# Entry of the second convolution placed between the count products of the passes around it, with its scale bounded from the weights

**Profiler page.** The page is one execution under the profiler, slowest core; times in us unless marked ns, Lnnn a source line. Parts: engine busy times, 40 slices in busy tenths (PEclk is TensorE's granted clock), DMA queues, the critical chain, the costliest instruction groups (busy, mean ns, idle before and its releaser), DMA issues.

```text
span 3053.6 us, 39654 instructions
## 1 busy us (share of the span) xinstructions
PE 2275.3 (75%) x14187; PEld 1775.8 (58%) x14187; DVE 1314.2 (43%) x2799; ACT 375.8 (12%) x789; POOL 888.4 (29%) x638
## 2 busy tenths in 40 slices
PE   1033100069779999999988977999899995999997
PEld 1022100046557776778763456888688884788886
DVE  7899999954431111111127743113311667111111
ACT  0011000000015000004002202000210000222221
POOL 4888888878800000000011300000100001233332
PEclk6566555579989999999998969999999996999998
DMA  9943333398550999950460000444234434566665
GB/s 338 339 67 48 42 55 48 35 310 249 137 192 0 181 260 218 261 172 0 137 192 0 0 1 11 150 145 148 83 119 150 138 103 128 162 194 208 185 191 170
DMA packets 287137, 425.19 MB, mean 139 GB/s; under 512 B 165698, under 2 KB 222553, under 8 KB 286975
## 3 DMA queue, kind: packets, MB, share of 16 engines
q1 hardware_dynamic: 104895, 295.72, 29.9%
q10 hardware_dynamic: 109760, 108.33, 13.1%
q0 software_dynamic: 72400, 20.04, 7.8%
HBM read 306.57 MB, written 100.17 MB: 133 GB/s over the span
## 4 chain that ended last, share of the span: by engine, by line
PE 59%; POOL 16%; DVE 10%; issue 7%; DMA 5%; ACT 2%; DVEq 0%; ACTq 0%; SPq 0%; POOLq 0%
PE ps L1762 16%; PE ps L2008 8%; PE ps L2009 8%; POOL at_counts L552 8%; POOL odd_counts L552 7%; PE ps L2088 6%; PE ps L1780 4%; PE ps L1694 4%; PE ps L2079 4%; DMA x_sum<-harena 2%; PE ps L1951 2%; PE ps L1848 2%; DMA xrows<-odd_counts 1%; PE ps L1977 1%; DMA harena<-xn_rows,harena 1%
## 5 line engine op out<-in xcount | busy, mean ns | idle before, releaser
L2008 PE MATMUL ps<-harena,ring 128*128 128x257 f16 x2500 | 556.7, 275 | 3.7 <-DVE harena L1361 2.7
L2009 PE MATMUL ps<-harena,ring 128*128 128x256 f16 x2500 | 556.4, 274 | 0.0
L1762 PE MATMUL ps<-ring,harena 128*128 128x320 f16 (+1 forms) x4000 | 539.2, 297 | 1.4 <-ACT tarena L713 0.8
L1762 PEld LDWEIGHTS ps<-ring,harena 128*128 128x128 f16 x4000 | 391.9, 98 | 144.6 <-issue 3.1
L1056 DVE SCALAR_TENSOR_TENSOR late<-ring,ps 128x1024 f16<-128x1024 f32 x312 | 378.9, 1275 | 12.3 <-DMA ring<-key_rows 10.1
L552 POOL DMA_INDIRECT at_counts<-harena x208 | 330.7, 1590 | 110.0 <-issue 104.0
L552 POOL DMA_INDIRECT odd_counts<-harena x208 | 328.7, 1580 | 63.7 <-issue 61.8
L2008 PEld LDWEIGHTS ps<-harena,ring 128*128 128x128 f16 x2500 | 243.7, 97 | 43.2 <-DVE harena L1427 3.8
L2009 PEld LDWEIGHTS ps<-harena,ring 128*128 128x128 f16 x2500 | 243.2, 97 | 33.0
L1786 PE MATMUL ps<-ident,sc 128*1 128x128 f32 x8 | 2.1, 365 | 288.5 <-DVE sc L1004 288.5
L2088 PE MATMUL ps<-ring,harena 128*128 128x256 f32 x896 | 202.2, 384 | 7.8 <-ACT harena L902 6.6
(11 more groups left out here) (382 smaller groups left out, 2620.1 us busy)
## 6 DMA issues: line engine op xcount, KB each, us to landing
ring<-at_counts SPq DMA_DIRECT2D x150, 800.0 KB, 4.5
ring<-L_ffn_W SPq DMA_DIRECT2D x64, 1024.0 KB, 5.5
ring<-ad_counts SPq DMA_DIRECT2D x50, 800.0 KB, 4.2
ring<-key_rows SPq DMA_DIRECT2D x52, 512.0 KB, 3.8
at_counts<-tarena ACTq DMA_DIRECT2D x5, 4000.0 KB, 15.0
odd_counts<-tarena ACTq DMA_DIRECT2D x5, 4000.0 KB, 27.2
xrows<-odd_counts SPq DMA_DIRECT2D x25, 800.0 KB, 8.3
at_counts<-ring ACTq DMA_DIRECT2D x25, 800.0 KB, 7.5
```

Source lines behind the costliest of these rows:

```text
L1762: ins = M(ps[:, 2 * f + h, 0:c], part[:, t, (2 * k + f) * P:(2 * k + f + 1) * P], chunk[q][:, s, h * HB:h * HB + c], start=(t == 0 and par ...
L2008: M(ps[:, i, 0:F + 1], lhs, hh[:, t, 0:F + 1], start=(t == 0), stop=False)
L2009: ins = M(ps[:, i, 0:F], lhs, hl[:, t, :], start=False, stop=(t == T - 1))
```

**Old kernel.**

| | us |
|---|---|
| median of 3 executions | 3054.23 (3053.55 to 3055.42) |
| the profiled execution, its own time | 3055.43 |
| its span in the profile | 3053.6 |
| TensorE busy, share of the span | 2275.3, 75% |
| VectorE busy | 1314.2, 43% |
| ScalarE busy | 375.8, 12% |
| GpSimd busy | 888.4, 29% |

**Task.**

```python
def _hconv(x, W, b, src, dst, n):
    xt = x @ W
    ones = jnp.ones(src.shape, xt.dtype)
    D = jax.ops.segment_sum(ones, src, num_segments=n)
    B = jax.ops.segment_sum(ones, dst, num_segments=n)
    Dinv = jnp.where(D > 0, 1.0 / D, 0.0)
    Binv = jnp.where(B > 0, 1.0 / B, 0.0)
    m = jax.ops.segment_sum(xt[src], dst, num_segments=n) * Binv[:, None]
    out = jax.ops.segment_sum(m[dst], src, num_segments=n) * Dinv[:, None]
    return out + b
...
h = _prelu(_hconv(x, W1, b1, src, dst, n), a)
h = _hconv(h, W2, b2, src, dst, n) + x
return _prelu(h, a)
...
x = x + _L1_gnn_ref(_layernorm(x, axis=-1), edge_index, ...)
```

**Change tried.** The rows of a hidden block are written straight to the tile that TensorE turns. Their entry is worked off within the next block of count products: after every second run of five pairs, from the fifth run on, TensorE does one tile's product and the next tile's transposes. Blocks 0 to 3 are entered in blocks 1 to 4 of pass 1, and block 4 in the first block of pass 2. The transposes go to bank 5 and the products to banks 6 and 7. The scale of the second entry is no longer taken from the hidden rows: in the attention stage the column norms of both weight matrices, the bias and the slope of the activation give a bound, and both entries' scales come from one chain on VectorE. GpSimd's copies of the hidden rows, the maxima over them and the scale chains through TensorE go.

```diff
         def scale_of(k):
-            return sc[:, 4:7] if k == 2 else sc[:, 0:3]
+            return sc[:, 4:7] if k in (2, 4) else sc[:, 0:3]
...
+        def turn_out(k, i):
+            return ps[:, i % 2, 0:F] if k == 0 else ps[:, 5, 0:F]
+
+        def product_out(k, i):
+            return ps[:, 2 + i % 2, 0:F] if k == 0 else ps[:, 6 + i % 2, 0:F]
...
-            rows, tps = conv[0:2]
-            pool.wait_ge(c_h, NB)
-            with pool.Fori(0, NB) as b:
-                for i in range(BT):
-                    pool.wait_ge(tps, b * BT + (T + i + 1))
-                    pool.nop(nofuse=True)
-                    nc.gpsimd.tensor_copy(urow[:, i:i + 1, :], rows2[:, bass.ds(b * BT + i, 1), :]).then_inc(rows, 1)
...
-            wait(c_sum, 2)
-            nc.scalar.activation(wnorm, ps[:, 7, 200:202], ACT.Sqrt, scale=float(F)).then_inc(c_norm, 1)
+            wait(c_square, 4)
+            nc.scalar.activation(wnorm, wsquare, ACT.Sqrt, scale=float(F)).then_inc(c_norm, 1)
...
+            _, c_tps, c_tcp, c_xps, c_high, _ = conv
+
+            def conv_copy(t, i, k):
+                wait(c_tps, t + (k * T + BT + 1))
+                nc.scalar.activation(feat[:, 0:2, i * P:(i + 1) * P], turn_out(k, i).rearrange("p (f c) -> p f c", f=2), ACT.Copy).then_inc(c_tcp, 1)
+
+            def conv_high(t, i, k):
+                wait(c_xps, t + (k * T + 1))
+                nc.scalar.activation(conv_halves[0][0][:, bass.ds(t, 1), 0:F], product_out(k, i).unsqueeze(1), ACT.Copy, scale=scale_of(3 + k)[:, 0:1]).then_inc(c_high, 1)
+
+            def second_entry(t0):
+
+                for i in range(BT + 1):
+                    if i >= 1:
+                        conv_high(t0 + (i - 1), i - 1, 1)
+                    if i < BT:
+                        conv_copy(t0 + i, i, 1)
...
+            with act.Fori(1, NB) as b:
+                second_entry(b * BT - BT)
+            second_entry(T - BT)
+            edge_high(2)
...
             for k in range(2):
-                V.scalar_tensor_tensor(out=late[:, 1024:1536], in0=wr[:, 1024 + k * 512:1536 + k * 512], scalar=1.0, in1=wr[:, 1024 + k * 512:1536 + k * 512],
-                                       op0=ALU.mult, op1=ALU.mult, accum_out=wsquare[:, k:k + 1]).then_inc(c_square, 1)
-                dve.wait_ge(c_square, k + 2)
+                matrix = wr[:, 1024 + k * 512:1536 + k * 512]
+                V.tensor_tensor(squares[k], matrix, matrix, ALU.mult).then_inc(c_square, 1)
+            o.mark(V.tensor_reduce(bound[:, 1:2], bconv[0], AX.X, ALU.max, apply_absolute_value=True))
+            step(V.scalar_tensor_tensor(out=steepest, in0=slope, scalar=-1.0, in1=slope, op0=ALU.mult, op1=ALU.max))
+            o.mark(V.tensor_scalar(steepest, steepest, 1.0, None, ALU.max))
             dve.wait_ge(f_pe, 2)
...
+            dve.wait_ge(c_sum, 2)
+            V.tensor_reduce(wsquare, ps[:, 4, :].rearrange("p (k c) -> p k c", k=2), AX.X, ALU.max).then_inc(c_square, 1)
...
             dve.wait_ge(c_norm, 2)
-            step(V.tensor_copy(amax[:, 0:1], wnorm[:, 0:1]))
-            V.tensor_reduce(scale_of(3)[:, 2:3], amax[:, 0:1], AX.X, ALU.max).then_inc(sc_col, 1)
+            o.mark(V.tensor_copy(bound[:, 0:1], wnorm[:, 0:1]))
+            step(V.tensor_tensor(bound[:, 1:2], bound[:, 1:2], wnorm[:, 0:1], ALU.add))
+            step(V.tensor_scalar(bound[:, 1:2], bound[:, 1:2], steepest, wnorm[:, 1:2], ALU.mult, ALU.mult))
+            step(V.tensor_scalar(bound, bound, 1e-30, None, ALU.max))
+            step(V.tensor_scalar(bound.bitcast(i32), bound.bitcast(i32), 0x7F800000, None, ALU.bitwise_and))
+            step(V.tensor_scalar(two_scales[:, :, 1], bound, 2.0 ** -13, None, ALU.mult))
+            V.reciprocal(two_scales[:, :, 0], two_scales[:, :, 1]).then_inc(sc_ready, 1)
...
-            scale_power(3)
             V.memset(conv_halves[0][0][:, :, F:F + 2], 1.0).then_inc(c_ones, 1)
             dve.wait_ge(f_bias, 1)
-            scale_back(3)
...
-                    step(V.tensor_scalar(r, r, sc[:, 1:2], None, ALU.mult))
-                    V.scalar_tensor_tensor(out=zrows[:, i, :], in0=ps[:, i, 0:F], scalar=r, in1=bconv[0] if c == 1 else urows[:, i, :],
+                    step(V.tensor_scalar(r, r, scale_of(3 + c // 2)[:, 1:2], None, ALU.mult))
+                    V.scalar_tensor_tensor(out=zrows_of[c][:, i, :], in0=ps[:, i, 0:F], scalar=r, in1=bconv[0] if c == 1 else urows[:, i, :],
                                            op0=ALU.mult, op1=ALU.add).then_inc(c_read, 1)
...
-            for c in range(4):
-                if c == 2:
-                    o.settle()
-                    step(V.tensor_scalar(amax[:, :], amax[:, :], wnorm[:, 1:2], None, ALU.mult))
-                    half_scale(4, T)
-                    dve.wait_ge(sc_ready, 4)
-                    three_stages(dve.Fori(1, NB), nothing, nothing, conv_low(1))
...
-                    else:
-                        edge_means(b, c)
-                        step(V.tensor_scalar(negrows, zrows, 0.0, slope, ALU.min, ALU.mult))
-                        V.scalar_tensor_tensor(out=rows2[:, blk, :], in0=zrows, scalar=0.0, in1=negrows, op0=ALU.max, op1=ALU.add).then_inc(c_h, 1)
-                        dve.wait_ge(c_h, b + 1)
-                        o.mark(V.tensor_reduce(amax[:, blk], rows2[:, blk, :], AX.X, ALU.max, apply_absolute_value=True))
...
+            def hidden_block(b):
+
+                edge_means(b, 1)
+                step(V.tensor_scalar(negrows_of[1], zrows_of[1], 0.0, slope, ALU.min, ALU.mult))
+                V.scalar_tensor_tensor(out=urow, in0=zrows_of[1], scalar=0.0, in1=negrows_of[1], op0=ALU.max, op1=ALU.add).then_inc(c_h, 1)
+
+            def second_entry(t0):
+                for i in range(BT):
+                    conv_low(t0 + i, i, 1)
+
+            edges_out(0)
+            hidden_block(0)
+            with o.loop_from(1, NB, 3 * BT + 1) as b:
+                second_entry(b * BT - BT)
+                hidden_block(b)
+            second_entry(T - BT)
+            edges_out(2)
...
-            pe.wait_ge(c_square, 3)
-            M(ps[:, 7, 200:202], ones[:, :], wsquare, start=True, stop=True).then_inc(c_sum, 1)
...
+            pe.wait_ge(c_square, 3)
+            for k in range(2):
+                for d in range(2):
+                    ins = M(ps[:, 4, k * F:(k + 1) * F], ones[:, :], squares[k][:, d * F:(d + 1) * F], start=(d == 0), stop=(d == 1))
+            ins.then_inc(c_sum, 1)
...
+            def conv_turn(t, i, k):
+                pe.wait_ge(c_tcp, t + (k * T + (1 if k == 1 else 2 - before(i))))
+                for f in range(2):
+                    ins = nc.tensor.transpose(turn_out(k, i)[:, f * P:(f + 1) * P], urow[:, i, f * P:(f + 1) * P], ident[:, :])
+                ins.then_inc(c_tps, 1)
+
+            def conv_product(t, i, k):
+                pe.wait_ge(c_tcp, t + (k * T + 2))
+                pe.wait_ge(c_low, t + (k * T + 2 - before(i)))
+                for d in range(2):
+                    ins = M(product_out(k, i), feat[:, d, i * P:(i + 1) * P], wconv[k][:, d, :], start=(d == 0), stop=(d == 1))
+                ins.then_inc(c_xps, 1)
...
+            def second_entry(b, t0):
+
+                def between(n):
+                    if n == BT - 1:
+                        pe.wait_ge(c_h, b + 1)
+                    i = (n - (BT - 1)) // 2
+                    if n >= BT - 1 and (n - (BT - 1)) % 2 == 0 and i <= BT:
+                        if i >= 1:
+                            conv_product(t0 + (i - 1), i - 1, 1)
+                        if i < BT:
+                            conv_turn(t0 + i, i, 1)
+                return between
...
+            def conv_sums(b, c, between=nothing_between):
...
+                    if c == 2 and isinstance(b, int):
+                        pe.wait_ge(c_low, T + (q * BT + BT + 1))
...
+                    for n, (s, i) in enumerate(sorted(order, key=lambda si: si[1]) if q in (0, NB - 1) else order):
...
-                    ins.then_inc(chunk_used[q], 1)
...
+                        if n == BT * BT - 1:
+                            ins.then_inc(chunk_used[q], 1)
+                        if n % BT == BT - 1:
+                            between(q * BT + n // BT)
+
+            with pe.Fori(0, NB) as b:
+                conv_sums(b, 0)
+            conv_sums(0, 1)
+            with pe.Fori(1, NB) as b:
+                conv_sums(b, 1, second_entry(b - 1, b * BT - BT))
+            conv_sums(0, 2, second_entry(NB - 1, T - BT))
+            with pe.Fori(1, NB) as b:
+                conv_sums(b, 2)
```

More of the change, by code:

```diff
@@ L248, in build @@
         wnorm = late[:, 532:534]
+        bound = late[:, 534:536]
+        steepest = late[:, 536:537]
+        squares = [late[:, 1024 + k * 512:1536 + k * 512] for k in range(2)]
+        two_scales = sc[:, :].rearrange("p (k c) -> p k c", k=2)
+        zrows_of = {3: zrows, 1: runs(tarena[:, T * F:T * F + BT * F], a=BT)}
```

(93 more changed lines are left out.)

**Outcome.** The edit saved 0.71% of the run time.

| | before | after |
|---|---|---|
| median of 5 executions | 3055.42 us | 3035.05 us |
| lowest and highest | 3053.55 to 3065.41 | 3030.20 to 3040.42 |
| ratio, 95% interval | | 0.9929 (0.9906 to 0.9951) |
| span of the profiled execution | 3053.6 | 3030.9 |
| TensorE busy, share of the span | 2275.3, 75% | 2267.3, 75% |

The kernel became faster by 0.7%, some 20 us.

A forecast was written before the change was run, and what follows sets the result against it. It took TensorE to bound the four count passes, but not the gap between passes 1 and 2. The gap's 50.4 us less 29.5 us of entry work takes 20.9 us off, giving 3033.3 us, between 3027 and 3041.

The forecast's parts named there:

- The gap, in which the count products stand still or run slowly between passes 1 and 2: Between passes 1 and 2: 48.6 us for the second convolution's entry plus 1.8 us lost in slow count products, worth 50.4 us.
- The entry's TensorE work, 27.0 us: Second entry: two transposes and four product instructions for each of 25 tiles, 1.08 us a tile, remain and lengthen the passes.
- 0.1 us a tile for switching between fp32 and fp16 products: Entry inside the passes: 0.1 us a tile added for switching product kinds, bringing the entry's added cost to 29.5 us.
- The hidden block is there in time: Block entry: hidden rows ready 3.7 us after their pass ends, first transpose after 5.5 us of count products, so no wait.
- ScalarE's copy fits into the distance: Between a tile's transposes and product: ten pairs of count products, 2.2 us, against one copy on ScalarE.
- the way to a slower kernel that was named: Inside the pass, 25 tiles each make TensorE wait 1.33 us: 60.3 us against 50.4, 3064 us; slower with chance 0.03.
- The scale: Ahead of the second entry: the change takes away the maximum and scale chain, counted within the 50.4 us gap.
- The attention stage, taken as nothing: Attention stage: the bound removes one scale chain and adds small VectorE steps, taken as nothing.

**Why the prediction was right.**

The main cause of the measured gain is that TensorE no longer stands still between passes 1 and 2. The entry of the second convolution stood there with its own chain through ScalarE and VectorE; worked off between the count products, it costs only its own TensorE time. The stretch from VectorE's last read of the sums of pass 1 to its first read of those of pass 2 fell from 73.50 to 28.46 us, less by 45.0, and 21.7 us of entry work came into pass 1: 23.3 us saved. With the other stretches the profiled span fell by 22.7 us. The forecast was 3033.3 us, 20.9 less than before; measured were 3035.05, by the medians 20.4 less. The mechanism and its two large terms held; that the gain by the medians comes within 0.5 us of the forecast one is luck, since executions of one kernel spread over 10 us and a term of 2.5 us was wrong.

- *The gap, in which the count products stand still or run slowly between passes 1 and 2, is worth 50.4 us.* This held. The stretch shrank by 45.0 us though the first block of pass 2 now holds 5.4 us of entry work, together 50.4. By what ended them, they were 3.7 us of tail until the hidden rows were there, 4.1 us of maximum and scale chain until the first transposes at 2181.36, 40.8 us of entry, and 1.8 us of slow count products after it.
- *The entry's TensorE work, 27.0 us, stays and lengthens the passes.* It does, and at that price: a block of pass 1 grew from 27.41 to 32.84 us, 1.09 a tile, where the sum of a tile's instructions in the chain is 1.08. With each product computed twice a block grew by another 4.31 us, against 4.35 of added instructions. The rest of the entry's 40.8 us, 13.8, is gone. TensorE was idle for 8.1 of it, waiting for ScalarE and VectorE; the other 5.7 went where the pipeline emptied at each wait and to a granted clock of 0.79 in the first 8.7 us, in shares that no run separates.
- *0.1 us a tile for switching between fp32 and fp16 products.* No row stood behind this term, and it was too large: the steps follow each other in the chain at 0.22, 0.11 and 0.86 us without anything between, so it measured 0.0 and its 2.5 us weren't lost. It is the one term of the sum that was mis-sized, and it moved the forecast by less than the spread of the executions.
- *The hidden block is there in time, and ScalarE's copy fits into the distance.* Both held: no wait of TensorE stands in a block of pass 1, and the chain goes from product to product. With each tile's product right behind its transposes TensorE waited 0.53 us a tile for the copy and lost 0.80, a block took 36.83 us, and 19.7 us of the gain went. So the way to a slower kernel that was named, TensorE waiting at each of the 25 tiles inside the pass, is a real mechanism, if cheaper than the 1.33 us a tile and 3064 us that it was priced at (that kernel took 3054.71 us); it is the ten pairs of count products between the two steps that keep it away. The 1.33 us had been another wait, for VectorE's low half of an earlier product. The chain after shows none of that kind either, but no run took the distance of that step away.
- *The scale.* With the bound from the weights alone, and the entry left between the passes, the stretch between them fell by 3.35 us, to 70.15, out of the 45.0 of the whole change. That is less than the 4.1 us of the chain, because GpSimd's copy of the first tile then stands on the path. The bound's larger worth follows from the code: with a maximum over all hidden rows no tile's product could be scaled before the last block of pass 1 is read. The bound does seem to cost 0.7 us elsewhere: the stretch from the first to the last read of pass 2 took 118.1 us before and 118.7 in all four kernels with the bound.
- *The attention stage, taken as nothing.* The stretch from the last count product of the graph layers' passes (the last one starts at 1585.6 before, 1587.8 after) to the first product behind the attention (1796.7 and 1799.5) grew by 0.6 us, and that from there to the first count product of the convolutions (1898.0 and 1899.7) shrank by 1.1. Together it is -0.5 us.

The 1.8 us of slow count products are the clock: in the 3.90 us after the entry of the kernel before the granted clock was 0.56, so most of the time at the lower of the two levels, 1.2 GHz, after a stretch in which TensorE waited by turns for ScalarE and VectorE. With the scale alone changed it was 0.56 there again; with the entry inside the passes it stays at 1.00. The Trainium skill, "TensorE: Matmul & The Clock Gate", section "What's actually happening", says that the gate goes by how busy the engine has been recently; the trace agrees around the entry, at 0.56 and 1.00, but in pass 3, told next, the granted clock fell though the profile counts TensorE as busy for 99% of the time.

Pass 3 differs without the change having touched it. From its first read to its last it took 139.1 us before and 137.6 after, and 137.7, 137.7 and 139.1 in the kernels with the scale alone, without the distance and with the products twice. The traces put this down to the clock as well. Between the blocks of this pass stand small products that route rows to the experts, and while they run or behind them the granted clock falls to 0.50, for 3 to 10 us. In the five traces a block with them takes 34.8 to 34.9 us at a mean granted clock of 0.95, 36.2 to 36.4 at 0.91 and 37.8 at 0.86. The three such blocks had 0.86, 0.95 and 0.95 before and 0.91, 0.95 and 0.95 after, which makes the 1.5 us. Why the fall lasts longer one time than another stays open.

**What to carry to other kernels.**

A stage that hands a tile from engine to engine can cost far more than its TensorE work when it stands alone (40.8 us against 27.0 here), and only that work (27.1 us here) when it is spread over a stretch that TensorE fills, provided that the distance between two steps of a tile is longer than the other engines' step: here 2.2 us against a round trip that cost 0.80. To spread it, look for what makes the stage wait for the end of the one before; here it was a maximum over all rows, and a bound that is known beforehand took its place. Price such a change as the gap's whole length, less the moved work at the rate of the chain in its steady stretch, with nothing added for alternating types.

**What the runs showed of the hardware that was not expected.**

- Alternating between fp32 and fp16 products cost TensorE nothing: a step of two fp32 transposes took 0.22 us and one of four fp32 product instructions 0.86, between fp16 products at 0.11 each, the same as in the entry where only fp32 followed fp32.
- One wait of 0.53 us in the stream cost 0.80 us: the products' starts are 0.11 us apart but each takes 0.27 from start to end, so a wait also loses what overlaps.
- The one profiled execution that was far too long lost its time far ahead of the change. In the five profiled executions, of before, after, the scale alone, the product right behind its transposes and the products twice, the last count product of the graph layers' passes starts at 1585.6, 1587.8, 1586.9, 1621.1 and 1590.5 us, though the first starts between 636.3 and 637.0. The late one has a span of 3085.9 us, where the median of its kernel is 3054.71. TensorE waits in it once for 34.2 us, until 1400.1, for ScalarE, whose queue issues transfers that turn the edge counts up to 1398.3; in the other four this wait is 5.7 to 8.2 us. A gain of 20 us is read more surely from one stretch of a trace than from totals that can move by 30.
